# Attention with an fp8 branch on 8 cores: x normalised and turned on the chip, bf16 parts read from fp32 words, causal masks of turned scores on GpSimd, and new queue orders

## The chip, the cores and the metric

The kernel runs as one program on the 8 cores of one Trainium2 chip, with no traffic between cores. Each core has TensorE (PE), VectorE (DVE), ScalarE (ACT) and GpSimd (POOL), each with its own in-order queue, and SyncE (SP), which here only issues DMAs. The metric is the device time of the slowest core in microseconds. The kernel before has a median of 71.39 us in 3 runs (71.09 to 72.07).

## What is computed

x has the shape (2, 1024, 256). It is normalised over its last axis, and the result xn goes two ways. The output is x plus both.

```python
xn = (x - mean) / sqrt(var + 1e-5)
q = xn @ Wq ; c_kv = xn @ Wkv_down ; k = c_kv @ Wk_up ; v = c_kv @ Wv_up     # 16 heads of 16
qf, kf = rope(q), rope(k)                    # 4 plain dims and 12 turned ones for each head
attn = softmax(causal(qf @ kf.T / 4)) @ v
xq = fp8_round(xn / s) * s ; wq = fp8_round(W / t) * t    # s, t: largest of 128 elements / 448
out = x + attn + xq @ wq.T
```

## The kernel before

A core takes one batch entry and 4 of the 16 heads, and so 64 of the 256 output columns. The 1024 rows lie in 8 tiles of 128; two tiles are a chunk (`c`, 4 of them). The last axis comes in two halves of 128.

*Head.* SP loads `wqd` (both weights, turned), x by chunk (`xs`), x turned by chunk (`xt_sb`), the rope table and the ffn weight. PE step `fold` multiplies the weights into one matrix `wfold` (q, k, v columns; centred, so that the mean of x falls out). Step `A.c` multiplies the loaded turned x with it (L777). The factor 1/std is made by `stats`, `aggr`, `var`, `root`, `recip` and four small POOL steps (`rstd.c`), and goes into the rope table (`tab.c`) and into v. DVE step `prod.c` reads the projection with the table and `sum.c` joins the two products.

*Splitting.* q and k are fp32 and are each cut into three bf16 parts, so that six slots of 16 make 96 rows of a product. Step `part1` casts, `rest` subtracts, `part2` casts and `part3` subtracts and casts. `turn.c.t` turns the parts on PE (24 small transposes for q, 24 for k of a chunk), and ACT or DVE evicts them into `qk`.

*Scores twice.* Step `s.i.u` makes scores with queries on partitions in a 512-column unit, only to find each row's largest (`block_max`, L680 on DVE, 36 of them). `max.s`, `high.s` and `low.s` make the negated maximum of a stage as two bf16 parts, and `shift.i` (L831) lays them into two more rows of `qk`, one tile a time. Step `t.s.q.h` makes the scores again with keys on partitions, the maximum already taken off by those rows (98 rows), and ACT takes the exponential (L589). `pv.s.q` sums them with v (L869), `oev`, `ot`, `inv` and `out` evict, turn back, divide and add. The causal mask is a product of an identity with a matrix of -1e30 in front of each diagonal score block (L813 and L845). The queries go in five stages (`STAGES`: tiles 0-1, 2-3, 4-5, 6, 7).

*The fp8 branch.* `xc` subtracts the mean, `amax`, `scale` and `qinv` make the scale of 128 elements, and `vq`, `abs`, `floor`, `raise` and `round` round to fp8 by adding and subtracting a large number. `xdt` turns the result, `ffn` multiplies it with the weight in three bf16 parts (`wparts`) and `fadd` adds it to x. Most of this is on POOL, at 1.0 to 1.5 us a step.

The order of each engine's queue is written out by hand in `PE_STEPS`, `ACT_STEPS`, `DVE_STEPS` and `POOL_STEPS`; every step waits for semaphores, so a step that waits holds all behind it on its engine. `warm.n` is n products of zeros. PSUM has eight banks: three for score units, two for turned scores (`T_BANKS`), one for the ffn branch (`L_BANK`), one for sums, and one (`M_BANK`) for `wt`, `shift` and `ot`, one at a time.

## Time and profile before

| what | value |
|---|---|
| median of the runs | 71.39 us (71.09 to 72.07) |
| span of the profiled execution, slowest core | 69.6 us (cores: 68.0 to 69.6) |
| PE busy | 57.4 us, 82% |
| DVE busy | 49.1 us, 71% |
| ACT busy | 46.5 us, 67% |
| POOL busy | 47.3 us, 68% |
| DMA | 2.83 MB, mostly before 13 us |
| chain that ended last | PE 42%, DVE 28%, DMA 10%, POOL 7% |

The page below shows the span in 40 slices of 1.74 us, a digit for the tenths in which an engine was busy.

```profile
PE   3945999996648393999999999999979999999910
DVE  2379018897999999999989959999927872042130
ACT  5200525159987965669979868897896979886610
POOL 4999004787799999499899966799529947040600
DMA  0859998000000000000000000000000000100022
```

DMA fills the first slices, in which DVE, ACT and POOL are idle for a time; DVE is full from the eighth slice to the middle; PE is full from the eighteenth to the end.

### The profile page before, as it was taken

The page shows a single profiled execution, that of the slowest core. Times are in us where ns is not written, and L with a number is a line of the kernel's source. Part 1 is how long each engine was busy: PE and PEld are TensorE (multiplying, and loading weights), DVE is VectorE, ACT ScalarE, POOL GpSimd, SP SyncE. Part 2 cuts the span into 40 slices and gives each one's busy share as a digit, 9 for nine tenths or more (in the row PEclk, how much of TensorE's full clock was granted, in tenths as well). Part 3 has the DMA queues.
Part 4 walks back from the last instruction along what each step waited for, and adds up shares of the span by engine and source line. Part 5 has one row for each costly group of instructions (what it writes and reads, how often), then busy time and mean ns, then how long its engine had stood idle before and what let it go on. Part 6 is the DMA issues. An engine that isn't in the chain of part 4 may idle for free.

```text
span 69.6 us, 2057 instructions; the slowest of 8 cores (68.0 to 69.6 us)
## 1 busy us (share of the span) xinstructions
PE 57.4 (82%) x749; PEld 35.2 (51%) x759; DVE 49.1 (71%) x136; ACT 46.5 (67%) x91; POOL 47.3 (68%) x84
## 2 busy tenths in 40 slices
PE   3945999996648393999999999999979999999910
PEld 1305597881527181355637535744534776576500
DVE  2379018897999999999989959999927872042130
ACT  5200525159987965669979868897896979886610
POOL 4999004787799999499899966799529947040600
PEclk9999999999999999999999999999999999999996
DMA  0859998000000000000000000000000000100022
...
DMA packets 3737, 2.83 MB, mean 41 GB/s; under 512 B 1296, under 2 KB 3728, under 8 KB 3728
## 3 DMA queue, kind: packets, MB, share of 16 engines
...
q8 instruction: 6, 0.10, 0.6%
q14 instruction: 3, 0.02, 0.1%
...
## 4 chain that ended last, share of the span: by engine, by line
PE 42%; DVE 28%; DMA 10%; POOL 7%; issue 5%; SPq 3%; ACT 0%; POOLq 0%; DVEq 0%
PE ps L869 13%; DVE block_max L680 11%; PE ps L849 10%; DMA xs<-x 10%; PE ps L822 8%; DVE amax L723 3%; DVE shift_parts L697 2%; POOL tabs L449 2%; PE ps L831 2%; PE ps L908 2%; PE ps L793 2%; PE ps L845 1%; PE ps L878 1%; PE ps L895 1%; DVE raised L327 1%
## 5 line engine op out<-in xcount | busy, mean ns | idle before, releaser
L680 DVE TENSOR_REDUCE block_max<-ps 128x1 f32<-128x512 f32 (+2 forms) x36 | 22.7, 678 | 3.2 <-PE ps L822 3.0
L589 ACT ACTIVATE probs<-ps 128x512 f32<-128x512 f32 x36 | 20.2, 595 | 4.1 <-PE ps L849 3.3
L822 PE MATMUL ps<-qk 96*128 96x512 bf16 (+2 forms) x56 | 12.5, 304 | 1.5 <-DVE block_max L680 1.1
L849 PE MATMUL ps<-qk 98*128 98x128 bf16 (+1 forms) x108 | 13.1, 238 | 0.4 <-issue 0.3
L869 PE MATMUL ps<-probs,v_sb 128*17 128x128 f32 (+1 forms) x216 | 12.2, 313 | 0.0
L849 PEld LDWEIGHTS ps<-qk 98*128 98x128 bf16 x108 | 7.6, 97 | 3.8 <-ACT probs L589 1.5
L327 POOL TENSOR_SCALAR raised<-raised 128x512 f32<-128x512 f32 x4 | 5.9, 1484 | 2.6 <-ACT raised L572 2.6
L757 PE MATMUL ps<-zeros_bf 128*128 128x512 bf16 x16 | 6.2, 521 | 1.4 <-DVE zeros_bf L615 1.2
L777 PE MATMUL ps<-wfold,xt_sb 128*128 128x192 f32 x32 | 6.8, 371 | 0.2 <-DMA xt_sb<-xt 0.2
L822 PEld LDWEIGHTS ps<-qk 96*128 96x128 bf16 x56 | 4.7, 97 | 4.1 <-DVE block_max L680 1.8
L777 PEld LDWEIGHTS ps<-wfold,xt_sb 128*128 128x128 f32 x32 | 6.0, 219 | 1.3 <-DMA xt_sb<-xt 0.6
L793 PE MATMUL ps<-ident_bf,split 128*32 128x128 bf16 x192 | 4.7, 220 | 2.1 <-DVE split L338 1.0
L579 ACT ACTIVATE qk<-ps 2x512 bf16<-2x512 f32 x8 | 4.7, 589 | 2.4 <-PE ps L831 2.2
L558 ACT ACTIVATE qk<-ps 96x1024 bf16<-96x1024 bf16 x6 | 5.9, 1013 | 0.5 <-PE ps L793 0.5
L869 PEld LDWEIGHTS ps<-probs,v_sb 128*17 128x17 f32 x216 | 4.3, 96 | 3.7 <-issue 1.9
L480 POOL TENSOR_TENSOR summed<-scaled,raised 128x512 f32<-128x512 f32 (+1 forms) x5 | 5.8, 1158 | 0.2
L627 DVE BATCH_NORM_STATS2 stats<-xs 128x6 f32<-128x256 f32 x8 | 3.0, 416 | 3.9 <-DMA xs<-x 3.9
L513 POOL TENSOR_TENSOR base<-xs,ffn_sb 128x128 f32<-128x128 f32 x4 | 1.8, 456 | 5.7 <-DVE ffn_sb L743 5.7
L793 PEld LDWEIGHTS ps<-ident_bf,split 128*32 128x32 bf16 x192 | 3.7, 96 | 3.7 <-DVE split L338 1.5
L496 POOL TENSOR_TENSOR quantized<-summed,raised 128x512 bf16<-128x512 f32 x4 | 5.1, 1274 | 0.1
L471 POOL TENSOR_TENSOR scaled<-xc,qinv 128x512 f32<-128x512 f32 x4 | 4.2, 1061 | 0.7 <-DVE qinv L733 0.7
L743 DVE TENSOR_TENSOR ffn_sb<-ps,qscale 128x256 f32<-128x256 f32 x4 | 1.7, 422 | 4.2 <-PE ps L908 4.2
...
## 6 DMA issues: line engine op xcount, KB each, us to landing
...
```

Source lines behind the costliest of these rows:

```text
L327: tensor_scalar(big, big, LEAST_RAISED, None, ALU.max).then_inc(floored[c], 1)
L480: nc.gpsimd.tensor_tensor(work_of(summed, c), work_of(scaled, c), work_of(raised, c), ALU.add)\
L496: nc.gpsimd.tensor_tensor(work_of(quantized, c), work_of(summed, c), work_of(raised, c), ALU.subtract).then_inc(rounded, 1)
L558: turn_evict(lambda to, of: nc.scalar.activation(to, of, ACT.Copy), e)
L589: nc.scalar.activation(probs[:, k % PR, h:h + heads, 0:n * P], ps[:, tbank(e), :].rearrange("p (h n) -> p h n", h=heads), ACT.Exp, scale=S ...
L680: nc.vector.tensor_reduce(block_max[:, i, h:h + heads, max_slot(unit)], ps[:, b, :].rearrange("p (h n) -> p h n", h=heads), axis=AX.X, op= ...
L757: nc.tensor.matmul(ps[:, M_BANK, :], zeros_bf[:, 0:P], zeros_bf[:, :], start=True, stop=True)
L777: ins = nc.tensor.matmul(to[:, :, t, :], xt_sb[:, a, i * P:(i + 1) * P], wfold[:, a, :].rearrange("p (k n) -> p k n", k=3), start=(a == 0) ...
L793: ins = nc.tensor.transpose(rows[:, at:at + P], split[:, c, (t * CT + a) * HG + h, first:first + 2, :] .rearrange("p s d -> p (s d)"), ide ...
L822: ins = nc.tensor.matmul(to, qk[0:SPLIT_ROWS, 0, i // CT, h0 + k, q0:q0 + P], keys, start=not has_diagonal, stop=True, skip_group_check=True)
L849: ins = nc.tensor.matmul(ps[:, tbank(e), k * n * P:(k + 1) * n * P], qk[:, 1, j // CT, h0 + k, j % CT * P:(j % CT + 1) * P], qk[:, 0, i // ...
L869: ins = nc.tensor.matmul(ps[32 * h:32 * h + VC, O_BANK, at:at + n * P], v_sb[:, j, h, :], probs[:, k % PR, h, 0:n * P], start=(j == 0), st ...
```

## The change

*Loads.* `xt` is gone. x comes laid out by partition and in five loads (`X_LOADS`: tiles 0, 1, 2-3, 4-5, 6-7). Wq goes straight into `wfold`, the other three weights come in one tensor, and ACT issues these and the table. Eight rows of `ones` come by DMA and not from a POOL memset.

*Normalising.* DVE makes 1/std itself (`square`, `cube`, `rstd`) and then xn for each tile (`xn.i`); PE turns it (`xt.c`), ACT evicts it, and `A.c` reads that. Table, v and the ffn branch need no factor any more: `tab`, `qscale`, `xc` and the centring of the weights are gone.

*bf16 parts.* The planes of `split` are fp32 now, and the bf16 part is the upper half of each word, read with a stride of two: no cast steps (`dup` copies the first plane, `rest` and `last` subtract). The same holds for `wt` and the shift. The shift has two rows for each head, and one transpose a tile makes them (104 rows in the turned product). Evictions of bf16 pairs on ACT are copied as fp32 words.

*Masks.* The product with `late_keys_t` in front of turned scores is gone. POOL sets the late half of the diagonal block of `probs` to zero after the exponential (`mask.s.q`, 8 of them), and the diagonal blocks are the first of a stage.

*Banks and buffers.* Three banks for turned scores, none for the ffn branch, whose `xdt` and `ffn` use the misc bank; six `probs` buffers and not four. The warming products behind the first seven are gone. All four orders are new.

The diff, cut to its core:

```diff
-L_BANK = 3
-O_BANK, M_BANK = 6, 7
-PR = 4
+T_BANKS = [3, 4, 5]
+O_BANK, M_BANK = 6, 7
+PR = 6
+X_LOADS = [(0, 1), (1, 1), (2, 2), (4, 2), (6, 2)]
...
-    return [(j, max(i0, j), i0 + n - max(i0, j), HG // (i0 + n - max(i0, j))) for j in range(i0 + n)]
+    return [(j, max(i0, j), i0 + n - max(i0, j), HG // (i0 + n - max(i0, j)))
+            for j in [*range(i0, i0 + n), *range(i0)]]
...
-    center stats.0 aggr.0 var.0 stats.1 recip.0 aggr.1 var.1 stats.2 recip.1 aggr.2 prod.0 var.2 stats.3 recip.2
+    set stats.0 aggr.0 stats.1 aggr.1 stats.2 recip.0 stats.3 square.0 aggr.2 cube.0 stats.4 rstd.0 aggr.3 xn.0
+    stats.5 recip.1 xn.1 square.1 aggr.4 cube.1 aggr.5 stats.6 rstd.1 recip.2 stats.7 square.2 aggr.6 cube.2 xn.2
...
-    rstd.0 tab.0 rstd.1 tab.1 sum.0 rstd.2 tab.2 part3.0 rstd.3 sum.2 tab.3 qscale.0 qscale.1 vq.w rest.2 vq.0
+    mask.0.0 mask.0.1 vq.1 mask.1.0 mask.1.1 vq.2 raise.1 raise.2 add.1 mask.2.0 round.1 mask.2.1 vq.3 add.2 raise.3
...
-        def split_rest(eng, tensor_tensor, c):
-            eng.wait_ge(part1_ready, c + 1)
-            tensor_tensor(rest[:, c, :, :], rot[:, c, :, :], split[:, c, :, 0, :], ALU.subtract)\
-                .then_inc(rest_ready[c], 1)
-        def split_last(eng, tensor_tensor, c):
-            eng.wait_ge(part2_ready, c + 1)
-            tensor_tensor(split[:, c, :, 3, :], rest[:, c, :, :], split[:, c, :, 2, :], ALU.subtract)\
-                .then_inc(part3_ready[c], 1)
+        def split_rest(eng, tensor_tensor, c):
+            eng.wait_ge(rot_ready[c], 1)
+            tensor_tensor(split[:, c, :, 2, :], split[:, c, :, 0, :],
+                          split[:, c, :, 0, :].bitcast(BF16)[:, :, 1::2], ALU.subtract).then_inc(rest_ready[c], 1)
+        def split_last(eng, tensor_tensor, c):
+            eng.wait_ge(rest_ready[c], 1)
+            tensor_tensor(split[:, c, :, 3, :], split[:, c, :, 2, :],
+                          split[:, c, :, 2, :].bitcast(BF16)[:, :, 1::2], ALU.subtract).then_inc(last_ready[c], 1)
...
-            sp.dma_start(wqd_sb[:, :], wqd).then_inc(wqd_loaded, 16)
-            for c in range(CHUNKS):
-                tiles, cv = chunk_tiles(c), slice(c * CW, (c + 1) * CW)
-                sp.dma_start(xs[:, tiles, :], xv[:, tiles, :]).then_inc(x_loaded[c], 16)
-                if c == 0:
-                    sp.dma_start(spread[0:LATENT, COLS:FOLD], wkv).then_inc(wkv_loaded, 16)
-                sp.dma_start(xt_sb[:, :, cv], xtv[:, :, cv]).then_inc(xt_loaded[c], 16)
-                if c == 0:
-                    sp.dma_start(table_sb[:, :, :], table).then_inc(table_loaded, 16)
+            for k, (i0, n) in enumerate(X_LOADS):
+                sp.dma_start(xs[:, i0:i0 + n, :].rearrange("p t e -> p (t e)"), x[:, i0 * EMBED:(i0 + n) * EMBED])\
+                    .then_inc(x_loaded[k], 16)
+            sp.dma_start(qk[SPLIT_ROWS:ALL_ROWS, 1, :, :, :].rearrange("p c h n -> p (c h n)").bitcast(F32), ones)\
+                .then_inc(ones_loaded, 16)
...
-                    link(nc.gpsimd.tensor_tensor(newton[:, cs], inverse[:, cs], inverse[:, cs], ALU.mult))
-                    link(nc.gpsimd.tensor_tensor(newton[:, cs], newton[:, cs], variance[:, cs], ALU.mult))
-                    link(nc.gpsimd.tensor_scalar(newton[:, cs], newton[:, cs], -0.5, 1.5, ALU.mult, ALU.add))
-                    nc.gpsimd.tensor_tensor(rstd[:, cs], inverse[:, cs], newton[:, cs], ALU.mult).then_inc(rstd_ready, 1)
-                    nc.gpsimd.tensor_tensor(
-                        tabs[:, c, :, :, :], table_sb[:, cs, :].unsqueeze(2).to_broadcast([P, CT, HG, TABLE]),
-                        rstd[:, cs].unsqueeze(2).unsqueeze(3).to_broadcast([P, CT, HG, TABLE]), ALU.mult)\
-                        .then_inc(tabs_ready, 1)
-                    nc.gpsimd.tensor_tensor(
-                        quant_source(c)[0].rearrange("p (t a) n -> p t (a n)", t=CT),
-                        moments[:, chunk_tiles(c), 0].unsqueeze(2).to_broadcast([P, CT, EMBED]),
-                        xs[:, chunk_tiles(c), :], ALU.subtract).then_inc(xc_ready[c], 1)
+                elif e[0] == "mask":
+                    _, s, q = e
+                    _, _, _, heads = quads(s)[q]
+                    for h in range(0, HG, heads):
+                        tbank_done(pool, ("t", s, q, h))
+                    own = probs[:, pv_at["pv", s, q] % PR, :, 0:P]
+                    nc.gpsimd.affine_select(out=own, in_=own, compare_op=ALU.is_ge, fill=0.0, base=0,
+                                            pattern=[[0, HG], [1, P]], channel_multiplier=-1).then_inc(masked, 1)
...
-                    link(nc.gpsimd.tensor_copy(wt_parts[:, 0, :], wt[:, :]))
-                    link(nc.gpsimd.tensor_tensor(wt_rest[:, :], wt[:, :], wt_parts[:, 0, :], ALU.subtract))
-                    link(nc.gpsimd.tensor_copy(wt_parts[:, 1, :], wt_rest[:, :]))
-                    nc.gpsimd.tensor_tensor(wt_parts[:, 2, :], wt_rest[:, :], wt_parts[:, 1, :], ALU.subtract)\
-                        .then_inc(wt_ready, 1)
+                    misc_done(pool, ("wt",))
+                    for part in range(1, PARTS):
+                        ins = nc.gpsimd.tensor_tensor(wt[:, part, :], wt[:, part - 1, :], upper(wt[:, part - 1, :]),
+                                                      ALU.subtract)
+                        if part < PARTS - 1:
+                            link(ins)
+                    ins.then_inc(wt_ready, 1)
...
-                    nc.scalar.activation(split[:, c, :, 0:2, :], rot[:, c, :, :].unsqueeze(2)
-                                         .to_broadcast([P, 2 * CT * HG, 2, HEAD_DIM]), ACT.Copy).then_inc(part1_ready, 1)
-                    nc.scalar.activation(split[:, c, :, 2, :], rest[:, c, :, :], ACT.Copy).then_inc(part2_ready, 1)
+            act.dma_start(wkdv_sb[:, :], wkdv).then_inc(wkdv_loaded, 16)
+            act.dma_start(wfold[:, :, 0:COLS], wq.rearrange("p (a n) -> p a n", a=EH)).then_inc(wq_loaded, 16)
+            act.dma_start(table_sb[:, :, :], table).then_inc(table_loaded, 16)
+                    tbank_inc(nc.scalar.copy(xt_sb[:, c, :, :].rearrange("p a n -> p (a n)"), ps[:, tbank(e), :]), e)
+                    nc.scalar.copy(split[:, c, :, 1, :], split[:, c, :, 0, :]).then_inc(dup_ready[c], 1)
+                    tbank_inc(nc.scalar.copy(
+                        qk[0:SPLIT_ROWS, t, c, :, :].rearrange("p h n -> p (h n)").bitcast(F32),
+                        ps[0:SPLIT_ROWS, tbank(e), :]), e)
+                    nc.scalar.copy(
+                        qk[SPLIT_ROWS:ALL_ROWS, 0, i0 // CT, :, q0:q0 + n * P].bitcast(F32),
+                        ps[SPLIT_ROWS:ALL_ROWS, M_BANK, 0:n * P // 2].unsqueeze(1)
+                        .to_broadcast([2 * HG, HG, n * P // 2]))\
+                        .then_inc(misc_drained, 1)
...
-                    nc.vector.tensor_copy(shift_parts[:, tiles, :, 0], neg_max[:, tiles, :]).then_inc(high_ready, 1)
-                    nc.vector.tensor_tensor(shift_parts[:, tiles, :, 1], neg_max[:, tiles, :],
-                                            shift_parts[:, tiles, :, 0], ALU.subtract).then_inc(shift_split, 1)
+                    nc.vector.scalar_tensor_tensor(newton[:, cs], inverse[:, cs], -0.5, inverse[:, cs], ALU.mult,
+                                                   ALU.mult).then_inc(square_ready, 1)
+                    nc.vector.scalar_tensor_tensor(newton[:, cs], moments[:, cs, 1], LN_EPS, newton[:, cs], ALU.add,
+                                                   ALU.mult).then_inc(cube_ready, 1)
+                    nc.vector.scalar_tensor_tensor(rstd[:, cs], newton[:, cs], 1.5, inverse[:, cs], ALU.add,
+                                                   ALU.mult).then_inc(rstd_ready, 1)
+                    nc.vector.tensor_scalar(xn[:, i, :], xs[:, i, :], moments[:, i, 0:1], rstd[:, i:i + 1],
+                                            ALU.subtract, ALU.mult).then_inc(xn_ready, 1)
+                    halves = shift[:, tiles, :, :].bitcast(BF16)
+                    nc.vector.tensor_tensor(halves[:, :, :, 3], shift[:, tiles, :, 0], halves[:, :, :, 1],
+                                            ALU.subtract).then_inc(low_ready, 1)
...
-                        ins = nc.tensor.matmul(ps[:, tbank(e), a * FOLD:(a + 1) * FOLD],
-                                               centered_sb[:, a * P:(a + 1) * P], spread[:, :], start=True, stop=True)
-                    pe.wait_ge(xt_loaded[c], 16)
-                    for h in range(HG):
-                        ins = nc.tensor.matmul(ps[SPLIT_ROWS:ALL_ROWS, M_BANK, h * P:(h + 1) * P],
-                                               shift_parts[:, i, h, :], ident_bf[:, :], start=True, stop=True)
-                    has_diagonal = i == j
-                    if has_diagonal:
-                        to = ps[:, tbank(e), :].rearrange("p (h n) -> p h n", h=heads)[:, :, 0:P]
-                        nc.tensor.matmul(to, ident_bf[:, :], late_keys_t[:, 0:heads, :], start=True, stop=False,
-                                         skip_group_check=True)
+                    for a in range(EH):
+                        for t in range(CT):
+                            ins = nc.tensor.transpose(ps[:, tbank(e), (a * CT + t) * P:(a * CT + t + 1) * P],
+                                                      xn[:, c * CT + t, a * P:(a + 1) * P], ident[:, :])
+                    ins.then_inc(t_filled, 1)
+                            words = split[:, c, (a * 2 + t) * HG + h, :, :].rearrange("p s d -> p (s d)")
+                            parts = words.bitcast(BF16)[:, 1::2]
+                    for t in range(n):
+                        parts = shift[:, i0 + t, :, :].rearrange("p h w -> p (h w)").bitcast(BF16)[:, 1::2]
+                        ins = nc.tensor.transpose(to[:, t * P:(t + 1) * P], parts, ident_bf[:, :])
+                    if i == j:
+                        pe.wait_ge(masked, mask_at["mask", s, q] + 1)
+                    else:
+                        tbank_done(pe, max((("t", s, q, h) for h in range(0, HG, heads)), key=exp_at.get))
```

Three places of the new orders, as each engine's instructions stand in its queue. The names are those of the program's buffers; a row is a source line, the operation, what it writes and reads, the shape, and how often in a row.

DVE before, from the first chunk's statistics to the first product with the rope table (`rot` and `by_sin`):

```order
L627 BN_STATS stats<-xs 128x6 x2
L633 BN_AGGR moments<-stats 128x2 x2
L638 TENSOR_SCALAR variance<-moments 128x2
L627 BN_STATS stats<-xs 128x6 x2
L642 RECIPROCAL inverse<-deviation 128x2
L633 BN_AGGR moments<-stats 128x2 x2
L638 TENSOR_SCALAR variance<-moments 128x2
L627 BN_STATS stats<-xs 128x6 x2
L642 RECIPROCAL inverse<-deviation 128x2
L633 BN_AGGR moments<-stats 128x2 x2
L655 TENSOR_TENSOR rot<-ps,tabs 128x256
L657 TENSOR_TENSOR by_sin<-ps,tabs 128x16x6
```

DVE in the change, from the reciprocal of chunk 0's scale (`qinv.0`) to the last step ahead of the first score reduction:

```order
L641 RECIPROCAL qinv<-unit_scale 128x4
L565 TENSOR_TENSOR split<-ps,table_sb 128x16x16
L566 TENSOR_TENSOR by_sin<-ps,table_sb 128x16x6
L568 TENSOR_TENSOR by_sin<-ps,table_sb 128x16x6
L631 TENSOR_REDUCE amax<-xn 128x4
L565 TENSOR_TENSOR split<-ps,table_sb 128x16x16
L566 TENSOR_TENSOR by_sin<-ps,table_sb 128x16x6
L568 TENSOR_TENSOR by_sin<-ps,table_sb 128x16x6
L304 TENSOR_TENSOR split<-split,by_sin 128x16x12 x2
L550 TENSOR_SCALAR xn<-xs,moments,rstd 128x256
L584 COPY qk<-ps 96x1024
L631 TENSOR_REDUCE amax<-xn 128x4
```

The first shows chunk 1's statistics (which wait for its load) ahead of the reciprocal of chunk 0. In the second, the products of chunks 1 and 2, the last `xn` and two `amax` stand ahead of the first score reduction, which is the next row.

PE before, around the first turned scores (`late_keys_t` is the mask product, `shift_parts` the shift):

```order
L831 MATMUL ps<-ident_bf,shift_parts 2x128 x4
L813 MATMUL ps<-late_keys,ident_bf 128x128
L822 MATMUL ps<-qk 128x512 x2
L845 MATMUL ps<-late_keys_t,ident_bf 128x2x128
L849 MATMUL ps<-qk 128x256 x2
L793 MATMUL ps<-ident_bf,split 32x128 x24
L885 MATMUL ps<-ident,w_deq 128x64 x2
L793 MATMUL ps<-ident_bf,split 32x128 x24
L822 MATMUL ps<-qk 128x512 x2
L831 MATMUL ps<-ident_bf,shift_parts 2x128 x4
L845 MATMUL ps<-late_keys_t,ident_bf 128x2x128
L849 MATMUL ps<-qk 128x256 x2
```

PE in the change, around the same place:

```order
L734 MATMUL ps<-qk 128x512
L734 MATMUL ps<-qk 128x256 x2
L725 MATMUL ps<-late_keys,ident_bf 128x128
L734 MATMUL ps<-qk 128x512
L745 MATMUL ps<-ident_bf,shift 8x128 x2
L708 MATMUL ps<-ident_bf,split 32x128 x24
L725 MATMUL ps<-late_keys,ident_bf 128x2x128
L734 MATMUL ps<-qk 128x256 x2
L756 MATMUL ps<-qk 128x256 x4
```

The mask products in front of the turned scores (L845) are gone, the shift is two transposes for both tiles, and the turned scores stand after eleven score units as before.

POOL in the change, where masks (L379) stand between steps of the fp8 rounding; before, the same stretch of its queue held rounding and `xc` steps only:

```order
L415 TENSOR_TENSOR wt<-wt 128x128 x2
L410 TENSOR_TENSOR quantized<-summed,raised 128x512
L379 AFFINE_SELECT probs<-probs 128x4x128 x2
L387 TENSOR_TENSOR scaled<-xn,qinv 128x512
L379 AFFINE_SELECT probs<-probs 128x4x128 x2
L387 TENSOR_TENSOR scaled<-xn,qinv 128x512
L320 TENSOR_SCALAR raised<-raised 128x512 x2
L395 TENSOR_TENSOR summed<-scaled,raised 128x512
L379 AFFINE_SELECT probs<-probs 128x4x128
L410 TENSOR_TENSOR quantized<-summed,raised 128x512
L379 AFFINE_SELECT probs<-probs 128x4x128
```

What moved: the four masks of stages 0 and 1 stand around `vq.1`, and those of stage 2 behind two `raise` steps and one `add`.

## Rows read from the trace of the kernel before

**Rows 1.** Busy time by stretch: stretch, length, busy us (instructions), clock, DMA share, GB/s.

```profile
0.00:10.20 10.20, 7.29 (x19) 4.23 (x20) 4.04 (x11) 2.86 (x6) 5.77 (x17) 1.00 0.72 177
10.20:23.40 13.20, 10.16 (x141) 7.55 (x142) 12.17 (x49) 9.29 (x24) 10.53 (x29) 1.00 0.15 51
23.40:30.20 6.80, 4.66 (x74) 2.52 (x76) 6.73 (x13) 4.68 (x8) 5.79 (x8) 1.00 0.01 2
30.20:66.00 35.80, 34.95 (x518) 20.78 (x523) 25.50 (x63) 29.38 (x53) 24.98 (x32) 1.00 0.02 4
66.00:69.60 3.60, 0.33 (x1) 0.14 (x1) 0.63 (x3) 0.28 (x1) 0.17 (x1) 0.82 0.25 55
```

**Rows 2.** The chain that ended last: start us, us, engine, what, line, instructions.

```profile
26.74 0.65 DVE shift_parts L697
27.39 2.40 DVE block_max L680 x4
...
30.67 0.56 PE ps L793 x24
31.23 0.27 PE ps L885 x2
...
32.61 0.32 PE ps L831 x4
...
37.97 0.22 PE ps L895 x4
```

**Rows 3.** VectorE in order of time: start us, us, instruction, idle before it.

```profile
2.83 0.42 DVE L619 TENSOR_REDUCE row_sum<-wqd_sb 128x1 f32<-128x256 f32 x1 [1.57 <-DMA wqd_sb<-wqd]
...
5.20 1.70 DVE L638 TENSOR_SCALAR variance<-moments 128x2 f32<-128x2 f32 x1
10.22 0.75 DVE L627 BATCH_NORM_STATS2 stats<-xs 128x6 f32<-128x256 f32 x2 [3.33 <-DMA xs<-x]
...
12.97 0.42 DVE L655 TENSOR_TENSOR rot<-ps,tabs 128x256 f32<-128x256 f32 x1 [0.24 <-POOL tabs L449]
...
13.64 0.16 DVE L638 TENSOR_SCALAR variance<-moments 128x2 f32<-128x2 f32 x1
```

**Rows 4.** Groups of instructions by form: line, engine, operation, count, busy us, mean ns.

```profile
L589 ACT ACTIVATE probs<-ps 128x512 f32<-128x512 f32 x36 | 20.2, 595 | 4.1 <-PE ps L849 3.3
...
L327 POOL TENSOR_SCALAR raised<-raised 128x512 f32<-128x512 f32 x4 | 5.9, 1484 | 2.6 <-ACT raised L572 2.6
...
L579 ACT ACTIVATE qk<-ps 2x512 bf16<-2x512 f32 x8 | 4.7, 589 | 2.4 <-PE ps L831 2.2
...
L627 DVE BATCH_NORM_STATS2 stats<-xs 128x6 f32<-128x256 f32 x8 | 3.0, 416 | 3.9 <-DMA xs<-x 3.9
...
L723 DVE TENSOR_REDUCE amax<-xc 128x4 f32<-128x512 f32 x4 | 2.6, 668 | 0.0
...
L633 DVE BATCH_NORM_AGGREGATE moments<-stats 128x2 f32<-128x6 f32 x8 | 1.0, 164 | 0.0
...
L332 DVE TENSOR_TENSOR rest<-rot,split 128x256 f32<-128x256 f32 x2 | 0.8, 411 | 0.0
...
L412 POOL TENSOR_SCALAR_AFFINE_SELECT late_keys<-late_keys 128x512 bf16<-128x512 bf16 x1 | 0.7, 695 | 0.0
...
L621 DVE TENSOR_SCALAR centered_sb<-wqd_sb,row_mean 128x256 f32<-128x256 f32 x1 | 0.4, 353 | 0.0
```

**Rows 5.** POOL in order of time, at the start.

```profile
5.07 1.80 POOL L420 MEMSET qk<- 2x2048 f32 x1
```

**Rows 6.** TensorE in order of time, the projection A of four chunks.

```profile
8.34 2.45 PE L777 MATMUL ps<-wfold,xt_sb 128*128 128x192 f32 x8
10.96 4.35 PE L777 MATMUL ps<-wfold,xt_sb 128*128 128x192 f32 x24 [0.17 <-DMA xt_sb<-xt]
```

594 lines of the change are left out of this document (276 added, 318 removed).

## The prediction

> **What bounds the kernel now.** I read the spans of the cores first, then the busy time by stretch, then the chain of waits, and last the instruction rows at the joints. The stretches [rows 1] split the 69.6 us in four. Up to 10.2 us nearly nothing is bound by an engine: DMA carries 177 GB/s and VectorE is busy 4.04 us. From 10.2 to 30.2 us VectorE is the bound, 12.17 + 6.73 = 18.9 us busy out of 20.0. From 30.2 to 66.0 us it is TensorE, busy in 34.95 of 35.8 us, and the chain [rows 2] runs through TensorE rows there except for one piece on VectorE between 44 and 51 us. The last 3.6 us are the eviction, the last transpose, the division and the store.
>
> The head starts late because of an order and not because of work. VectorE takes the first x chunk at about 4 us, and then its queue holds `stats.1` in front of `recip.0`; that chunk lands at 10.22 us [rows 3], since the queue has 2.7 MB to bring, of which x is there twice. So the whole head of 10 us holds 4 us of VectorE work.
>
> The profiled execution's span is 69.6 us; the median of the runs is 71.39, so 1.8 us lie around the span, and I add them at the end.
>
> **The change, part by part.** *(a) The head, up to the first turned score (now at 30.2 us).* The transposed copy of x (1 MB of 2.7) is gone, and x comes in five loads, tile 0 alone. The same size of load, 128 KB in rows of 1 KB, landed at 2.83 us for `wqd` [rows 3], so VectorE can begin at 2.9. What its queue must do up to `low.0` (the step that lets the first shift go to TensorE), by the rows:
>
> - `stats` x8, 3.0 us, and `aggr` x8, 1.0 [rows 4]
> - 16 small steps for rstd (were on POOL and VectorE) at 0.16, as a two-element step takes [rows 3]: 2.6
> - `xn` x8, new, at the 0.35 of the one row of this form, `centered_sb` [rows 4]: 2.8
> - `amax` of w, 0.4 (an estimate from the next), and of four chunks, 2.6 [rows 4]: 3.0
> - `scale`, `qinv` of w and of chunk 0, four at 0.16: 0.6
> - `prod` x4: 12.97 to 13.64 [rows 3] is 0.67 for one, so 2.7
> - `rest` x2 at 0.41 [rows 4], `sum` x3 at the same 0.41 as a bound from above, `turn.0.0` at 0.7 (estimate, slightly more than an eviction of 512 words): 2.7
> - seven score reductions at 0.60, by 2.40 us for four [rows 2]: 4.2; `wt`, `max.0` and `low.0`: 0.8
>
> Together 23.4 us, so 26.3 us if VectorE never idles. It will idle: `stats.4` stands in front of `rstd.0`, and its load is number four, about 1.04 MB into the queues; at the 177 GB/s of the first stretch [rows 1] this is 6 us of transfer, at twice that 3. VectorE has 2.8 us of work before it, so it waits between 0 and 3 us there; and some tenths for A.0. I take 0.8 in all, since the later loads have 2 KB rows and the early mean counts the start-up: `low.0` ends at 27.1. From there TensorE transposes, ScalarE copies (0.59 [rows 4]) and the handovers cost 1.1 us. First turned score at **28.2**, 2.0 us before now. By both ends: 26.5 with neither idle nor the bound on `sum`, 31 with all of it.
>
> One thing speaks against it. The two-element step at 5.20 us took 1.70 us where its equal took 0.16 [rows 3], while POOL's 1.80 us memset ran from 5.07 [rows 5]. The Trainium skill, SBUF — State Buffer, "Who interferes with whom", says that a VectorE step of a fast two-port form and a POOL step take turns and the second one stands still for the whole of the first. The trace agrees, with 1.70 beside 1.80 us. In the new order `xn.0` to `xn.5` meet an empty POOL queue (its constants end at about 5 us), so I price them bare; `xn.6` and `xn.7` meet POOL's 1.48 us steps [rows 4]. Bare, the sum is 23.4; with two whole such waits it would be 26.4 and the first turned score at 31.2.
>
> *(b) TensorE's work from the first turned score to the last weighted sum (now 35.8 us).* As many score units are done before it, 11 of 36, so the difference is what is taken out:
>
> - the mask products in front of turned scores, 11 of them, 6 of 256 and 5 of 512 columns: 512 columns go in 0.22 us [rows 2], so 4096 take 1.8
> - `shift`: now four products of two rows for each tile, 0.32 us [rows 2], six tiles in the stretch, 1.9; then one transpose for each tile, at 0.22/4 [rows 2], 0.3: saves 1.6
> - one `turn` group (0.56) and `wt` (0.27) now fall ahead of the first turned score [rows 2]: 0.8
>
> That is 4.2 us. I give 0.3 back, since some shift rows in the same chain last 0.22 and not 0.32. 35.8 - 3.9 = **31.9 us**. `pv`, `t`, `s`, `xdt`, `ffn` and `ot` keep their columns. The warming products and the extra `xt` transposes lie in the head, where TensorE is not the bound. Reading bf16 out of upper halves (turn weights, `wt`, split planes) has no row; from below nothing, from above a doubling of the 24 turn weight loads of a group, which lie under VectorE's work; I take nothing.
>
> Other engines under it. ScalarE was 29.38 us busy in the stretch [rows 1], 20.2 of the whole being 36 exponentials at 0.595 [rows 4]; the change takes off two `turn` copies' halves and two shifts, so some 28 of 31.9: full, but not the bound. VectorE must do 25.5 us [rows 1], the same score units. POOL was busy 24.98 us; it gets eight masks of 128x512 at the 0.70 us of `late_keys` [rows 4] (that row is bf16, theirs is fp32), 5.6 us, and loses two `xc`, `qscale` and the splitting casts, about 3.5: 27 of 31.9. For this closer fit (ScalarE, and one misc bank that now also serves `xdt` and `ffn`) I add 0.6 us; three turned banks and six `probs` buffers work the other way.
>
> *(c) The tail* is the same chain, 3.6 us [rows 1], `ot.2` and its output now inside the last sums.
>
> Sum: 28.2 + 31.9 + 0.6 + 3.6 = 64.3 us of span, + 1.8 = **66.1 us**.
>
> **The rivals.**
> - *The head gives nothing.* VectorE's queue is as long as before and the loads or the port cost what the removed wait gave: first turned score at 30.2. For it: VectorE was already 94% busy from 10.2, and `xn` adds to it. Against it: 6 us of idle in the first 10. 66.1 + 2.0 = 68.1 us. Chance 0.18.
> - *More than I count.* `low.0` at 25.4, so first turned score at 26.5, no coupling: 66.1 - 1.7 - 0.6 = 63.8 us. Chance 0.16.
> - *TensorE at its lower clock.* The granted clock reads 1.00 in all stretches to 66.0 us [rows 1], yet the eight A products at 8.34 us took 2.45 us and the next 24 took 4.35, 1.45 for eight [rows 6]: the first came after an idle stretch, the others after dense work. This is the step from 1.2 to 2.4 GHz. The new order has seven warming products at the start and none behind, and the gap to `xt.0` is long. If A.1, A.2 and A.3 all run at the lower level that is 3 x 1.0 us, and they would reach the path through `prod`: 69.1 us. The Trainium skill, TensorE: Matmul & The Clock Gate, "PE-mode transpose", says that transposes don't bring the clock up as other products do; by it the new `xt` and `turn` steps would not help. Chance 0.10.
> - *Slower: POOL's masks gate the sums.* Each stage's first `pv` now waits for an exponential, then a POOL mask, and POOL goes in order: behind `raise.1`, `raise.2`, `add.1` stands `mask.2.0`, with 1.48 us a step [rows 4]. Behind the waiting `pv` on TensorE stands everything. With 1.0 us lost at each of eight masks: 66.1 + 8.0 = 74.1 us. It decides from 0.84 us a mask on (6.7 us in all, above 72.8). Against it: POOL has about 5 us of slack, and `t` groups stand between. Chance 0.06.
>
> **How the numbers follow.** My forecast, 64.9 to 67.6 us, has 0.50. About 2% is what a measurement here can tell from no change, so faster means below 69.96. The first two rivals and the forecast lie below it, the clock rival on its edge, the mask rival above; holding back some for unlucky queues, faster 0.84, same 0.09, slower 0.07. The range reaches from the better case, 63.6, to the clock case, 69.2.
>
> **What would show it.** First block_max row at about 20.5 us, not 23.4; first turned score at 28.2; from there to the last `pv` 32.5 us with TensorE over 95% busy; waits of `pv` on POOL under 1 us in all; A.0 at 2.45 us for eight rows and A.2 at 1.45. I am wrong if VectorE idles over 3 us before its first score reduction, if TensorE waits for POOL's masks, or if ScalarE turns out the bound of the body.

## The result and the profile after

| | before | changed |
|---|---|---|
| median of the runs, us | 71.73 (71.09 to 73.58, 4 runs) | 73.16 (72.83 to 73.41, 4 runs) |
| ratio to before | 1 | 1.0226, 95% interval 1.012 to 1.0332 |
| profiled span, slowest core (all cores), us | 69.6 (68.0 to 69.6) | 71.6 (70.2 to 71.6) |

The changed kernel is slower by 2.3% (at least 1.2% by the interval), where 66.1 us (63.6 to 69.2) was forecast. Some executions, whatever the kernel, show one die at a lower granted clock and take up to 5 us longer (the 73.58 us above is one); ratios leave them out, and three of the runs below have only one other execution, whose time is then given alone.

The busy time by stretch on the slowest core, core 7, cut at the places that answer to [rows 1] (10.20, first block_max, first turned score, last weighted sum), columns as there:

```profile
0.00:10.20 10.20, 4.32 (x11) 1.81 (x11) 2.25 (x11) 2.16 (x4) 1.61 (x11) 1.00 0.57 141
10.20:25.10 14.90, 11.04 (x92) 9.62 (x93) 13.30 (x56) 7.66 (x18) 6.48 (x8) 1.00 0.01 3
25.10:33.70 8.60, 8.13 (x160) 5.55 (x159) 8.13 (x17) 3.39 (x8) 7.01 (x11) 1.00 0.01 2
33.70:68.30 34.60, 33.08 (x468) 18.09 (x466) 24.21 (x56) 26.26 (x53) 23.74 (x29) 1.00 0.03 6
68.30:71.60 3.30, 0.33 (x1) 0.14 (x1) 1.00 (x5) 0.25 (x1) 0.58 (x2) 0.87 0.18 40
```

The first 10.2 us hold 2.25 us of VectorE's work; before they held 4.04 [rows 1]. The first block_max comes at 25.10 and not at 23.4, the first turned score at 33.70 and not at 30.2, and the stretch from there takes 34.60 us and not 35.8. So the head lost what the body gained, and more.

VectorE in the order of time at its start, columns as in [rows 3]:

```profile
3.65 0.43 DVE L523 BATCH_NORM_STATS2 stats<-xs 128x6 f32<-128x256 f32 x1 [2.31 <-DMA xs<-x]
...
7.74 0.43 DVE L523 BATCH_NORM_STATS2 stats<-xs 128x6 f32<-128x256 f32 x1 [3.44 <-DMA xs<-x]
...
9.60 0.43 DVE L523 BATCH_NORM_STATS2 stats<-xs 128x6 f32<-128x256 f32 x1 [1.22 <-DMA xs<-x]
...
17.12 0.43 DVE L565 TENSOR_TENSOR split<-ps,table_sb 128x256 f32<-128x256 f32 x1 [1.39 <-PE ps L691]
...
31.74 0.88 DVE L607 TENSOR_TENSOR shift<-shift 128x8 bf16<-128x8 f32 x1
```

VectorE stands for tile 0, for tile 1 and for tiles 2 and 3, together 6.97 us, and then 1.39 us for TensorE's first projection. After that it is nearly full up to the last row shown. TensorE in order of time:

```profile
12.30 1.11 PE L680 MATMUL ps<-ident,xn 128*128 128x128 f32 x4 [6.74 <-DVE xn L550]
14.18 2.90 PE L691 MATMUL ps<-wfold,xt_sb 128*128 128x192 f32 x8 [0.77 <-ACT xt_sb L453]
```

TensorE was idle for 6.74 us, and the first eight projection products (`A.0`) take 2.90 us, twice the 1.45 of eight at full rate [rows 6]. They take 2.90 on all eight cores. In the kernel before they took 1.88 to 2.90, 2.47 on the mean, so it paid a part of this too.

The chain that ended last, columns as in [rows 2]:

```profile
1.70 7.87 DMA xs<-x
...
14.18 2.90 PE ps L691 x8
...
31.82 0.80 DVE shift L607
...
35.94 3.58 DVE block_max L592 x6
...
46.67 3.68 DVE block_max L592 x6
...
52.05 0.74 DVE shift L607
...
57.07 1.04 DVE shift L607
58.10 0.04 issue
58.15 0.22 PE ps L745
```

By engine it is DVE 42%, PE 39%, DMA 11%; before PE 42%, DVE 28%, DMA 10%, POOL 7%. From 28.34 us on it lies mostly on VectorE up to 58.10, the end of the last `low` step, with two longer pieces on TensorE (44.6 to 46.7 and 52.8 to 56.6 us), and from there on TensorE's queue up to 68.27. In the kernel before, VectorE's last step in the body's chain is a `low` step (`shift_parts`) that ends at 50.92; the chain there:

```profile
49.86 1.06 DVE shift_parts L697
50.92 0.04 issue
50.96 0.33 PE ps L831 x3
```

Cut at the events below, the cores give nearly the same lengths, and the whole study can be read in one table. "x" is the start of `stats` on tiles 2 and 3 (mean of eight cores), which shows when they have landed; "head" runs from there to the first block_max, "scores" to the end of `low.4`, "rest" to the start of the last eviction of sums (`o_sb`), "tail" from there to the end:

| kernel | x | head | scores | rest |
|---|---|---|---|---|
| before | 8.85 | 13.2 to 13.9 | 34.0 to 34.1 (35.2 on two cores) | 8.6 to 8.7 |
| changed | 8.42 | 15.4 to 16.1 | 33.0 | 10.2 |

By the means over the cores x comes 0.4 us earlier with 1 MB less, the head is 2.2 us longer (15.6 and 13.4), the scores 1.3 shorter (33.0 and 34.3), the rest 1.5 longer, the tail some 0.2 shorter: -0.4 + 2.2 - 1.3 + 1.5 - 0.2 = +1.8 us, beside +1.7 on the mean of the spans (70.5 and 68.8).

The rest grew by 1.5 us, and the traces show a longer queue on TensorE there: between `low.4` and the last eviction the changed kernel has 40 turned-score products, 112 weighted sums, 8 transposes of `xdt` and 3 products of `ot`; before they were 36, 96, 4 and 1.

### The profile page after: what moved, and what is told of

The parts are those of the page before. It is cut to its first block, busy times and chain, and to the rows that moved or that the text cites. A ratio compares the mean times of both kernels' runs of the same rounds, so it can differ in the third digit from the quotient of the medians.

```text
span 71.6 us, 1947 instructions; the slowest of 8 cores (70.2 to 71.6 us)
## 1 busy us (share of the span) xinstructions
PE 56.9 (79%) x729; PEld 35.2 (49%) x729; DVE 48.9 (68%) x142; ACT 39.7 (55%) x82; POOL 39.4 (55%) x59
## 4 chain that ended last, share of the span: by engine, by line
DVE 42%; PE 39%; DMA 11%; issue 1%; ACT 1%; SPq 1%
DVE block_max L592 25%; DMA xs<-x 11%; PE ps L778 9%; PE ps L691 9%; PE ps L756 6%; PE ps L680 5%; DVE shift L607 5%; PE ps L734 2%; DVE stats L523 2%; PE ps L817 2%; DVE xn L550 2%; PE ps L787 2%; PE ps L708 1%; PE ps L725 1%; SPq L334 1%
## 5 line engine op out<-in xcount | busy, mean ns | idle before, releaser
L756 PE MATMUL ps<-qk 104*128 104x128 bf16 (+1 forms) x108 | 12.3, 238 | 0.0
L680 PE MATMUL ps<-ident,xn 128*128 128x128 f32 x16 | 3.7, 391 | 7.7 <-DVE xn L550 7.7
L756 PEld LDWEIGHTS ps<-qk 104*128 104x128 bf16 x108 | 7.4, 97 | 4.0 <-issue 2.4
L379 POOL TENSOR_SCALAR_AFFINE_SELECT probs<-probs 128x512 f32<-128x512 f32 x8 | 5.0, 634 | 6.0 <-ACT probs L494 6.0
L387 POOL TENSOR_TENSOR scaled<-w_sb,qinv 64x256 f32<-64x256 f32 x1 | 0.6, 606 | 13.2 <-DVE qinv L641 13.2
L320 POOL TENSOR_SCALAR raised<-raised 128x512 f32<-128x512 f32 (+1 forms) x5 | 6.8, 1363 | 0.8 <-ACT raised L475 0.8
L680 PEld LDWEIGHTS ps<-ident,xn 128*128 128x128 f32 x16 | 2.9, 204 | 8.3 <-DVE xn L550 8.2
L652 DVE TENSOR_TENSOR ffn_sb<-ps,unit_scale 128x256 f32<-128x256 f32 x4 | 1.7, 421 | 7.2 <-PE ps L817 7.1
L467 ACT COPY qk<-ps 96x512 f32<-96x512 f32 x6 | 3.4, 584 | 4.0 <-PE ps L708 4.0
L387 POOL TENSOR_TENSOR scaled<-xn,qinv 128x512 f32<-128x512 f32 x4 | 4.1, 1037 | 2.5 <-DVE qinv L641 2.5
L725 PE MATMUL ps<-late_keys,ident_bf 128*128 128x128 bf16 (+2 forms) x16 | 4.5, 278 | 0.3
```

Of the source, the lines that this page charges most:

```text
L320: tensor_scalar(big, big, LEAST_RAISED, None, ALU.max).then_inc(raised_ready[c], 1)
L379: nc.gpsimd.affine_select(out=own, in_=own, compare_op=ALU.is_ge, fill=0.0, base=0, pattern=[[0, HG], [1, P]], channel_multiplier=-1).then ...
L680: ins = nc.tensor.transpose(ps[:, tbank(e), (a * CT + t) * P:(a * CT + t + 1) * P], xn[:, c * CT + t, a * P:(a + 1) * P], ident[:, :])
L725: nc.tensor.matmul(to, ident_bf[:, :], late_keys[:, :].unsqueeze(1).to_broadcast([P, heads, P]), start=True, stop=False, skip_group_check= ...
L756: ins = nc.tensor.matmul(ps[:, tbank(e), k * n * P:(k + 1) * n * P], qk[:, 1, j // CT, h0 + k, j % CT * P:(j % CT + 1) * P], qk[:, 0, i // ...
```

## The experiments

All are edits of the changed kernel but one (e9). Ratios are to the kernel before. The theory after the first look: VectorE's queue is the limit from x's arrival to `low.4`, so that what counts is its start, what holds it (the half-rate TensorE, POOL at the `low` steps) and its own work. The rival is the prediction's: TensorE's work bounds the body.

**Warming products in front of `xt.0` (e1).**

```diff
-    warm.7 fold xt.0
+    warm.7 fold warm.15 xt.0
```

> The changed kernel with 15 products of zeros between fold and the first transposes of xn, in TensorE's idle time from 5.5 us on. Theory A (the idle stretch left TensorE at the lower clock, and VectorE waits 1.4 us for A.0): A.0's eight products take 1.45 us and not 2.90, the first transposes 0.6 and not 1.1, VectorE's wait of 1.4 us ahead of its first product goes, and the time falls by 1.4 to 2.0 us, from 73.2 to about 71.5. Rival (the loads and VectorE's queue alone set the head): within 0.4 us of 73.2.

72.89 us, ratio 1.0263 (1.0088 to 1.0438), so the expected 71.5 was missed. Only cores 0, 4 and 6 had a fast first projection, and there the head is 13.9 to 14.0; the others had 14.7 to 16.1. Core 0, then core 1, of this kernel, TensorE in order of time:

```profile
13.12 1.54 PE L691 MATMUL ps<-wfold,xt_sb 128*128 128x192 f32 x8 [0.77 <-ACT xt_sb L453]
```

```profile
12.14 2.90 PE L691 MATMUL ps<-wfold,xt_sb 128*128 128x192 f32 x8 [0.77 <-ACT xt_sb L453]
```

The half-rate products cost 1.5 us of head where they are cured. The edit alone doesn't cure them on the slowest core (core 7, head 15.5), so the time hardly moves. The idle time between warming and `xt.0` doesn't sort the cores: it is 2.55 us on core 0, which had the fast projection, and 1.95 on core 1, which had not.

**x in front of Wq and the table (e2).** Both loads move from ACT's queue to SP's, behind x.

```diff
-            act.dma_start(wfold[:, :, 0:COLS], wq...)
-            act.dma_start(table_sb[:, :, :], table)
+            sp.dma_start(...)   # both, behind the last load of x
```

> The changed kernel with the loads of Wq (pieces of 256 bytes) and of the rope table (896 bytes) issued by SP behind all of x, and not by ACT at the start. Theory B (the small pieces of the second queue take the DMA engines' first microseconds, and so x's tile 1 lands at 7.7 us though issued at 1.2): tiles 2 and 3 are there at about 7.5 us and not 9.6, and the time falls by 1.5 to 2 us, to about 71.5. Rival (the first 5 us are slow whatever is loaded, as in the kernel before): VectorE's third statistics step starts at 9 us or later again and the time stays within 0.4 us, or grows where Wq now comes late for A.0.

72.12 us, ratio 1.0142 (1.0048 to 1.0235). x comes at 7.62 on the mean, 0.80 earlier; head, scores and rest are as in the changed kernel. So two loads of 176 KB together cost x 0.8 us, and it goes through to the end: 1.0 us against 73.16, somewhat less than the 1.5 to 2 expected.

**1.8 us more on VectorE (e3)**, three reductions behind `s.6.3`'s.

```diff
+                    if e == ("s", 6, 3):
+                        for r in range(3):
+                            nc.vector.tensor_reduce(extra[:, r, :], quant_source(0)[0], ...)
```

> The changed kernel with three more reductions of 512 values on VectorE (results unused) behind the score unit s.6.3, 3 x 0.60 = 1.8 us of work in the middle of the stretch that the prediction gave to TensorE. Theory C (VectorE's queue sets the time up to the last shift): 1.6 to 1.9 us longer, 75.0. Rival, the prediction's (TensorE sets it): under 0.5 us longer.

75.95 us, ratio 1.0619 (1.0444 to 1.0794). "Scores" grows from 33.0 to 34.5 on core 0 and to 35.8 to 35.9 on the others, "rest" stays at 10.2. VectorE of core 0, then a window of core 0 and the same of core 1, columns as in [rows 1]:

```profile
42.39 1.86 DVE L599 TENSOR_REDUCE extra<-xn 128x4 f32<-128x512 f32 x3
```

```profile
47.00:52.00 5.00, 4.93 (x45) 3.06 (x43) 4.71 (x11) 4.93 (x10) 3.17 (x5) 1.00 0.00 2
```

```profile
47.00:52.00 5.00, 5.00 (x30) 3.39 (x30) 3.28 (x6) 3.45 (x8) 2.11 (x3) 0.66 0.00 2
```

On core 0 the 1.86 us cost 1.5, and `low.2` is 0.3 shorter (0.25 and not 0.56), so the work counts in full: VectorE had no slack there. TensorE is idle for 1.8 us meanwhile, on every core. The 1.4 us more on the seven others are not VectorE's: behind that idle time their TensorE ran for a few us at a lower granted clock (0.66 on core 1 in the window above, 1.00 on core 0), and six turned-score products took 1.42 us on core 1 and 0.81 on core 0.

**1.8 us less on TensorE (e4)**, no mask products in the score units that only find the maximum.

```diff
-                    has_diagonal = j + n == i + 1
+                    has_diagonal = False
```

> The changed kernel without the causal mask in the score units that only find the largest score: 8 tiles x 512 columns of TensorE work less, 1.8 us; the masks of the turned scores stay. Theory C (VectorE's queue): within 0.5 us of 73.2, the same number of score reductions being left. Rival (TensorE sets the stretch): 1.3 to 1.8 us less, 71.6.

73.91 us, ratio 1.0408 (1.0249 to 1.0567), so no gain. Scores are 33.0 (34.1 on one core) and rest is 10.2, as in the changed kernel; what makes it longer than 73.16 lies behind them, in the tail, which is 0.8 to 1.2 us longer on five cores (on core 5 the issue of the last three stores took 2.46 us and not 1.33); no run shows why. What the busy share hides is seen by two windows of 35.0 us, first the changed kernel on core 0, then this one on core 3, columns as in [rows 1]:

```profile
31.90:66.90 35.00, 33.50 (x477) 18.37 (x469) 24.59 (x56) 26.49 (x54) 23.75 (x29) 1.00 0.03 6
```

```profile
31.80:66.80 35.00, 32.99 (x472) 17.83 (x463) 24.53 (x56) 26.53 (x53) 23.73 (x29) 1.00 0.03 6
```

The eight products that are gone from this stretch stood in the profile with 2.2 us, but TensorE's busy time falls by 0.51 and the length by nothing. Matmuls overlap, so a row's time is not what its removal gives. A TensorE at 96% still did not set the length.

**The changed kernel again**, as the measure for the next three.

> The changed kernel itself, as the measure for the others of this set. All theories: 73.2 us, up to 0.4 apart with the landing of x.

It took 73.31 us. In the profile head is 15.2 to 15.9, scores 33.0 and rest 10.2 on six cores; on cores 4 and 5, with a granted clock of 0.86 and 0.79 over the span, scores are 35.3.

**The normalising of tiles 2 to 7 on ScalarE (e5).**

```diff
+                elif e[0] == "xn":      # in ACT's queue, tiles 2 to 7
+                    nc.scalar.activation(xn[:, i, :], xs[:, i, :], ACT.Identity, scale=rstd[:, i:i + 1],
+                                         bias=xn_bias[:, i:i + 1])
```

> The changed kernel with xn of tiles 2 to 7 made on ScalarE (scale and bias) and a two-element step for each of three chunks on VectorE to make the bias: 6 steps of 0.33 us pitch less, 3 of 0.1 more on VectorE. Theory C (VectorE's queue sets the time): of the 1.9 us, the four steps ahead of the first product fall into VectorE's wait for A.0, which grows from 1.4 to 2.7 us, and only xn.6 and xn.7 (0.3 + 0.6 us) and some small steps count: about 1.0 us less, 72.2. Rival (TensorE sets it from the first turned score on): no more than 0.4 us.

Slower: 75.07 us, head 16.5 to 19.0. ScalarE, then TensorE's waits between 9 and 25 us, on core 3 (waits: for whom, us, times, longest):

```profile
13.35 1.28 ACT L462 ACT_TABLE_LOAD   x1
...
16.58 0.59 ACT L466 COPY xt_sb<-ps 128x512 f32<-128x512 f32 x1 [1.73 <-PE ps L698]
17.06 1.09 ACT L459 ACTIVATE xn<-xs,xn_bias,rstd 128x256 f32<-128x256 f32 x2
```

```profile
PE ps L698 <- ACT xn L459: 1.7, 1, 1.7
```

The expectation was missed by the order that I gave it. In ScalarE's queue `xn.4` and `xn.5` stand behind the eviction of `xt.1`; that eviction waited 1.73 us for TensorE, where the transposes of `xt.1` stand behind the slow `A.0`; and then TensorE waits 1.7 us for `xn.4` and `xn.5`. The table load had ended before that wait and cost nothing here. What a better order would give was not tried. Scores fell to 32.6, and the `low` rows account for it: `low.0` lasts 0.23 and not 0.88, `low.1` 0.56 and not 0.33.

**No `low` steps (e6).** The second bf16 part of the shift stays zero.

```diff
-                    pe.wait_ge(low_ready, low_at[s] + 1)
+                    pe.wait_ge(max_ready, max_at[s] + 1)
```

> The changed kernel without the step low (the second bf16 part of each row's shift, which is zero now; a softmax stays the same under any common shift, so the output is the reference's up to rounding). The five steps last 0.88, 0.33, 0.57, 0.81 and 1.11 us, 3.7 together, where two of 8 elements would last about 0.15: they wait for POOL's steps. Theory C: all of it lies on the line that sets the end, 3 to 3.7 us less, about 69.9. Rival (another engine is close behind): the first 1 to 1.5 us only, since TensorE then is the bound; 71.9.

70.91 us, ratio 0.9876 (0.9791 to 0.9962). Scores and rest together are 40.8, and 43.2 before the edit: 2.4 us for five steps of four or eight numbers a partition, between the two expectations. Without them VectorE's line is no longer the longest: the chain of this run is 71% on TensorE and 10% on VectorE. By their rows the steps lasted 0.88, 0.33, 0.57, 0.81 and 1.11 us. POOL of the changed kernel, then VectorE beside it:

```profile
31.32 1.26 POOL L410 TENSOR_TENSOR quantized<-summed,raised 128x512 bf16<-128x512 f32 x1
35.28 0.63 POOL L379 TENSOR_SCALAR_AFFINE_SELECT probs<-probs 128x512 f32<-128x512 f32 x1 [2.70 <-ACT probs L494]
...
51.48 1.27 POOL L395 TENSOR_TENSOR summed<-scaled,raised 128x512 f32<-128x512 f32 x1
...
56.80 1.27 POOL L410 TENSOR_TENSOR quantized<-summed,raised 128x512 bf16<-128x512 f32 x1
```

```profile
35.62 0.33 DVE L607 TENSOR_TENSOR shift<-shift 128x8 bf16<-128x8 f32 x1
...
51.97 0.82 DVE L607 TENSOR_TENSOR shift<-shift 128x4 bf16<-128x4 f32 x1
...
56.98 1.11 DVE L607 TENSOR_TENSOR shift<-shift 128x4 bf16<-128x4 f32 x1
```

The POOL steps end at 32.58, 35.91, 52.75 and 58.07; the `low` steps that began under them end at 32.62, 35.95, 52.79 and 58.09. These four stood until POOL was done. The fifth (`low.2`, 0.57 us, ending at 44.10) ends with no POOL row, and what held it is not shown. The Trainium skill, SBUF — State Buffer, "Who interferes with whom", says that a VectorE step with two inputs in SBUF contends with a POOL step that reads SBUF, and that one of the two is shut out while the other holds the port. The trace agrees in the four. What e6 prices is the five steps with their wait; bare, at the 0.15 to 0.17 us of a free one, they would be about 0.8 us of the 3.7.

**Warming and x first together (e7)**, 22 + 3 warming products.

```diff
-    warm.7 fold xt.0 A.0
+    warm.7 fold warm.22 xt.0 warm.3 A.0
```

> The changed kernel with the loads of Wq and of the table behind x, and with 22 products of zeros between fold and xt.0 and 3 between xt.0 and A.0. In the earlier run with 15 products the cores whose A.0 took 1.54 us were 1.5 us faster from the landing of tiles 2 and 3 to the first score reduction (13.9 against 15.4). Theories A and B together: A.0 at 1.5 us on all cores, and tiles 2 and 3 on average 0.8 us earlier: 2.3 us less, 70.9. Rival: the products of zeros delay xt.0 where x lands early, and the gain stays under 1 us.

71.80 us, ratio 1.003 (0.9987 to 1.0073); 70.9 was expected. All cores have the fast first projection, and the head is 13.7 on cores 0, 2, 4 and 6 and 14.3 on core 3. On cores 1, 5 and 7 it is 16.0 to 16.6. Cores 0 and 1, TensorE in order of time:

```profile
5.49 5.41 PE L664 MATMUL ps<-zeros_bf 128*128 128x512 bf16 x22
11.02 0.66 PE L680 MATMUL ps<-ident,xn 128*128 128x128 f32 x4
```

```profile
5.56 7.40 PE L664 MATMUL ps<-zeros_bf 128*128 128x512 bf16 x22
12.79 0.60 PE L680 MATMUL ps<-ident,xn 128*128 128x128 f32 x4
```

On core 1 the 22 products took 2 us more, and were themselves what the first transposes waited for. The slowest core is one of these.

**The mask part undone (e8)**: turned scores take their mask from a product on TensorE again, and POOL's eight masks are gone.

```diff
+                    if i == j:
+                        nc.tensor.matmul(to, ident_bf[:, :], late_keys_t[:, :]..., start=True, stop=False)
-                        pe.wait_ge(masked, mask_at["mask", s, q] + 1)
```

> The changed kernel with the mask part undone: a product of the identity with -1e30 in front of each turned diagonal block on TensorE again (4096 columns, 1.8 us), and no mask steps on POOL (8 x 0.63 us). Theory C (from the first score reduction to the last shift VectorE sets the time, behind it TensorE's queue): only the products that fall behind the last shift count, one or two of 512 columns, and POOL's emptier queue lets low wait less: within 0.5 us of the changed kernel, 43.2 us from the first score reduction to the last eviction of sums. The prediction's theory (TensorE sets that stretch): 1.8 us longer. Rival (POOL's masks gate the sums): shorter by 1 us or more.

73.64 us, ratio 1.025 (1.0151 to 1.0349). Scores 33.2, rest 10.4: 0.4 us longer in all. The move of the masks to POOL is no cause of the loss, and on balance it is worth a fifth of the 1.8 us that I gave it.

That balance has two sides. Without POOL's masks the `low` steps get shorter (0.89, 0.17, 0.58, 0.16, 0.36: 2.2 us together and not 3.7), and with the products back TensorE is the longer line: the chain of this run is 61% on TensorE and 20% on VectorE, where the changed kernel has 39% and 42%. So the move took work off TensorE, and the masks in POOL's queue gave some 1.5 us of waiting to VectorE, on which the chain then lay.

**The kernel before without the transposed load (e9).** Its projection reads x as it lies, so q, k and v are not those of the kernel before.

```diff
-                sp.dma_start(xt_sb[:, :, cv], xtv[:, :, cv]).then_inc(xt_loaded[c], 16)
```

> The kernel before without its second load of x (1 MB of 2.7): the projection reads xs in place of the turned copy, so q, k and v are not the reference's, and all else is as it was. It shows what loading x once is worth by itself. Theory B2 (the first microseconds of DMA are slow whatever is loaded, 100 to 150 GB/s up to the second chunk): chunk 1 lands about 1 us earlier than 8.9 us on average, and the time falls by 1 us, 70.5. The prediction's sum (3 us of waiting gone): chunk 1 at 6 us, 2 to 2.5 us less. Rival: no change, VectorE's queue being full from 10 us on.

x at 7.64, head 13.2 (14.3 on one core), scores and rest as before. Seven of eight cores span 66.5 to 67.5 us, where before they span 68.0 to 69.6. It took 69.13 us, beside 71.23 to 72.19 of the kernel before. So the dropped megabyte is worth 1.2 us at x and about 1.5 on the mean of the spans. For the slowest core, which sets the time, it can be more: its x comes at 8.14 us at the latest and not at 10.22, and the one time is 2.1 to 3.1 us shorter. Whether it is worth the 2.0 us of the forecast's head is therefore not settled by this run.

**The parts together (e10)**: loads as in x first, 14 + 3 warming products, no `low` steps.

```diff
-    warm.7 fold xt.0 A.0
+    warm.7 fold warm.14 xt.0 warm.3 A.0
```

> Three parts at once in the changed kernel: x loaded ahead of Wq and the table, 14 products of zeros behind fold and 3 behind xt.0, and no step low. Separately they gave 1.0, 1.5 (on the cores where A.0 took 1.54 us) and 2.3 us. If they lie on one line, VectorE's, they add up: 4.5 us less than 73.2, about 68.7, and below the kernel before. If another engine comes up behind VectorE: 70 or more.

68.75 us (67.92 to 69.61), ratio 0.953 (0.938 to 0.9681): faster than both kernels. x at 7.41, head 13.7 to 13.8 (14.5 on one core), scores and rest 40.8 (42.4 on one core, where `A.3` took 2.67 us and not 1.52). The separate gains add up as expected (68.7). The chain by engine, and its window of the body on core 7:

```profile
PE 67%; DVE 17%; DMA 9%; issue 1%; SPq 1%; ACT 0%
```

```profile
22.50:63.30 40.80, 40.53 (x626) 23.70 (x624) 29.01 (x67) 29.28 (x60) 30.64 (x40) 1.00 0.03 6
```

TensorE is the bound here, 40.53 us of 40.80, as it is in e6 (40.8 us too). The forecast's own times give 40.2 us from first block_max to last sum (20.5 to 28.2, and 32.5 from there): its body exists once the `low` steps are off VectorE.

**x in two loads of four tiles (e11).**

```diff
-X_LOADS = [(0, 1), (1, 1), (2, 2), (4, 2), (6, 2)]
+X_LOADS = [(0, 4), (4, 4)]
```

> The changed kernel with x in two loads of 4 tiles (rows of 4 KB) in place of five of 1 and 2 KB. If the slow first microseconds come from small rows: tiles 2 and 3 land before 8.4 us (the average now), about 7.0, and the time falls by 1 us. If they come from the start itself or from bytes: the first half (512 KB) lands at 8 us or later, and stats.0, which now waits for 4 tiles, moves from 3.6 to 8: up to 1.5 us longer.

73.57 us, ratio 1.0276 (1.0176 to 1.0376), no gain. The first four tiles are there at 5.97 to 7.96, on the mean at 6.83, where tiles 2 and 3 came at 8.42: the landing is as expected of the case in which the small rows were slow, and the time is not. On core 0 VectorE then waits for ScalarE, whose queue stands behind the eviction of the folded weights (first VectorE's row, then TensorE's):

```profile
9.15 0.17 DVE L531 RECIPROCAL inverse<-deviation 128x2 f32<-128x2 f32 x1 [1.70 <-ACT deviation L446]
```

```profile
7.30 1.22 PE L668 MATMUL ps<-wkdv_sb 64*128 64x128 f32 x4 [2.90 <-DMA wkdv_sb<-wkdv]
```

The row of TensorE shows why: `fold` ran at 4.34 us in the changed kernel and now waits for its weights to 7.30. So x was early, and the small weights that `fold` needs came late in its stead.

## Why the prediction was wrong

Two steps of the forecast failed: in the head, VectorE's waiting of 0.8 us (6.5 were measured), and in the body, that TensorE's work alone sets its length. Step by step on core 7, in us (span 64.3 forecast, 71.6 measured):

| step | forecast | measured |
|---|---|---|
| first `stats` | 2.9 | 3.65 |
| VectorE idle for x and for TensorE up to `low.0` | 0.8 | 4.66 + 1.86 = 6.5 |
| VectorE's work up to there | 23.4 | 32.62 - 3.65 - 6.5 = 22.5 |
| first turned score | 28.2 | 33.7 |
| from there to the last sum | 31.9 + 0.6 | 34.6 |
| tail | 3.6 | 3.3 |

**(a) The head, "I take 0.8 in all": this is the step that failed first.** The list of VectorE's work was good (22.5 of 23.4), and so was the 1.1 us from `low.0` to the first turned score. The wait for load four was taken as the only one; but loads two and three were already late, at 7.74 and 9.60. Tile 0 was read as if it let the queue run, when behind `stats.1` stood nothing that could be done without tile 1. e9 shows what 1 MB less is worth by itself (x 1.2 us earlier), e2 that the second queue's loads took 0.8 of it back; the changed kernel kept 0.43. DMA of the changed kernel, core 7, GB/s in 40 slices of 0.3 us up to 12 us:

```profile
GB/s 0 0 0 0 0 7 137 159 149 162 152 170 134 102 54 89 38 101 153 222 309 361 379 376 413 388 240 102 79 67 64 95 67 41 27 20 7 0 0 0
```

It is at 38 to 102 GB/s from 3.9 to 5.4 us, and above 300 only from 6.0 to 7.8. But the rate is not the whole of it. Load three, all before it on both queues, and the table right behind it are 0.80 MB. The slices add up to that at about 6.7 us; but load three was complete only at 9.57, when 1.4 MB had come. Packets of the later loads went past its last ones: of the 384 packets of 2 KB (loads three to five, 128 each) 128 had ended by 6.60 us and 363 by 9.57. I priced a load by the bytes ahead of it, at 177 GB/s [rows 1] or twice that, and what VectorE waits for is the load's last packet.

**(a) again, "xn priced bare" and the clock.** `xn` was priced nearly right: seven of the eight steps lasted 0.38 to 0.41 us for the 0.35 forecast, and `xn.7` 0.70. The rival on the clock was right in its mechanism, at chance 0.10, and wrong in its place: it put the loss on `A.1` to `A.3`, where the forecast had `A.0` at 2.45 us all the same, and it fell on `xt.0` and `A.0`. `A.0` took 2.90 us on all cores; e1, e7 and e10 show what that costs: head 15.4 and more against 13.7 to 14.0, 1.5 us and more. With it cured, in e7 and e10, the head is 13.7 where nothing else delays it, within 0.3 us of the 13.4 before. `A.3` ran at full rate (1.52 us for eight), `A.1` and `A.2` on three cores (2.87 us for 16) and up to 0.8 us slower on the others, so three times 1.0 us was not it. It was added to nothing, since I held it a rival to the forecast and not a term of it. That was the fault: the warming products behind the first seven are in the list of what the change takes out. The rule on transposes that the prediction named was not separated from the idle time by any run here.

**(b) "TensorE's work, 35.8 - 3.9": the second step that failed.** Products that are taken off TensorE shorten the body only while the chain runs on it. The chain before ran on VectorE between 44 and 51 us, and I let it stand. In the new order it runs there up to 58.10: 34.6 us were measured for the 31.9 + 0.6 of the forecast. e4 prices 1.8 us of mask products at nothing, e3 prices 1.8 us on VectorE at 1.5 with TensorE at full clock, and e8 puts the move of the masks at 0.4 us, the waiting that POOL's masks bring included. The criterion that I gave, TensorE over 95% busy, came true (33.08 of 34.60) with the step being false, so it could not tell the cases apart.

**The `low` steps were not in the sum** beyond "`wt`, `max.0` and `low.0`: 0.8" and were never asked about in the body. They were already held now and then before (0.65 and 1.05 us against 0.15 to 0.17 for the others); in the new orders all five are long, 3.7 us of rows, and e6 gives 2.4 us back. I thought of POOL holding VectorE for `xn` alone.

**What held.** POOL's masks gate nothing (TensorE's weight loads waited 0.4 us for them in all, and e8), so the slower rival named the right sign by a mechanism that did not occur. What a mask does hold is `low.1`, and in e8, without masks, `low.3` and `low.4` are shorter too. "The head gives nothing" was the nearest case, and the head was worse than nothing: the first block_max 1.8 us later on the mean. The rest after `low.4`, which grew from 8.7 to 10.2 us, is TensorE's queue: 16 more sums, 4 more turned scores, 4 more transposes of `xdt` and two more products of `ot` stand behind it than before. No run has this order apart from the others.
